# Moving one accumulation behind a reciprocal in the attention loop, and reordering the start of the second attention

## The chip, the cores and the metric

The kernel runs on one core of one Trainium2 chip. The time is the device time of one execution in microseconds (us). The core has TensorE (matmuls, PE in the profile), VectorE (DVE), ScalarE (ACT), GpSimd (POOL) and the queue engine SyncE (SP), each with an instruction stream of its own that runs in program order. They meet through semaphores.

## The reference

The input holds 64 sequences of 23 patches, 1472 tokens in all, model width 512. Two layers are computed:

```python
h = tokenizer(x)                       # layernorm, 1024x512 matmul, layernorm
h = h + L0_attn(layernorm(h))          # gated attention with squared scores
h = h + L0_ffn(layernorm(h))           # 16 experts, top 4, and a shared expert
h = h + L1_attn(layernorm(h))          # rotary softmax attention, 16 heads
h = h + L1_ffn(layernorm(h))           # ternary weights, 8-bit rows
# L0_attn, for each of 8 key heads with 2 query heads each:
a = (q @ k.T / sqrt(128)) ** 2 * exp(gate)   # causal, in one sequence
y = (a @ v) / (sum(a) + 1e-6)
out = y @ Wc + bc
# L1_attn: softmax(rope(q) @ rope(k).T / sqrt(32)) @ v @ Wo
```

Matmuls in full precision are made of three fp16 products (high times high, high times low, low times high), which is what `split3` issues (L935 to L937).

## The kernel before, in words

**The head loop (L0 attention).** A loop runs over the 8 heads (`i`), and inside it four column blocks `c` of 368 tokens are written out. `g = 4i + c` numbers the blocks. For each block TensorE projects q, k and v (`head_project`), forms the scores (L1022), turns v (L1028), issues the output projection of the block before for the output quarters 0 and 1 (`out_proj`), the row sums of the weights (L1038), then `out_proj` for the quarters 2 and 3, and then the product of weights and values (L1049). In block 0 the places of `out_proj` are taken by projections; the output projection of block 3 follows at the end of the head. Each quarter of `out_proj` is six matmuls into one accumulator bank: quarters 0 and 2 use bank 6, quarters 1 and 3 use bank 7. VectorE empties a quarter into the running sum with `accumulate` (L1579). TensorE asks for a bank back with

```python
                for blk in blks:
                    pe.wait_ge(b_acc, free(4 * g + blk))
```

`free(n)` is `n + 1`, and `b_acc` starts at 2 and is raised by each accumulation, so quarter `blk` waits for the accumulation two quarters earlier. On VectorE a block is: the gate, weights `a` (L1605), two accumulations, then a wait for the row sums, the reciprocal (L1611), `a` times the reciprocal (L1612, which L1049 waits for), the low half of the next weights (`unit_a_lo`, L1405, in block 3), two more accumulations, expert weights to be split (`expert_lo`, L1405, in blocks 1 and 3), and the low half of y (L1624), which the next `out_proj` waits for.

**The start of the second attention.** After the experts, 12 row tiles of `h` get their routed sums: `returned(k)` adds four gathered rows for the tiles 0 to 5 (L1842 to L1845), and `shares` on GpSimd adds them by DMA for the tiles 6 to 11 (L539). `total_stats` and `deviations` give mean and variance for a group of three tiles, GpSimd takes the root (`turned_root`, L502), VectorE forms the shift (`group_shift`, L1437), ScalarE norms a tile (`normed`, L624), TensorE turns it (`row_turn_l1`, L930), ScalarE and VectorE take the high and low halves (`high` L629, `low` L1442). Then come per column block `c` the projections (`project`), the rotation (`rotate`, `rotated`, L1887 to L1903), `scores` (L1259, L1264), `centred` (L1912, L1913), the exponential and the weighted sum. Group 0 of tiles is needed for `project(0, ...)`, group 1 for `project(1, ...)`.

Of the kernel before, what the change touches and what calls it, by code (L numbers as in the profile page):

```python
# [41 lines left out]
GT = 3  # L42
# [37 lines left out]
def ready(n):  # L80

    return n + 3
# [65 lines left out]
def build(nc, t, out):  # L148
    ctx = ExitStack()
    with ctx:  # L150
# [341 lines left out]
        def _(pool):  # L492
# [49 lines left out]
            def shares(g, j):  # L542
                for k in range(GT * g, GT * g + GT):
                    share(k, j)
# [21 lines left out]
            def turned_root(g):  # L566
                x = slice(GT * g, GT * g + GT)
                root(rc_ask, 2 + g, rt_in[:, x], rt_out[:, x], rc_done)
# [7 lines left out]
            nc.gpsimd.memset(Fm["qp"][:, :, :, SL:], 0.0).then_inc(f_pad, 1)  # L576
            shares(2, 0)
            shares(2, 1)
            turned_root(1)
            pool.wait_ge(wa_lo, UNITS)  # L580
            nc.gpsimd.memset(st_a[:], 0.0).then_inc(f_pad, 1)
            shares(2, 2)
            shares(2, 3)
            shares(3, 0)
            turned_root(2)
# [330 lines left out]
        def _(pe):  # L916
# [333 lines left out]
            def scores(c):  # L1250

                if c == 0:
                    pe.wait_ge(f_mk, 1)
                if c == 1:
                    pe.wait_ge(f_sb, 1)
                if c > 1:
                    pe.wait_ge(f_lo, 4 * (c - 1))
                for g in range(G4):
                    nc.tensor.matmul(ps[:, 2 + g, 0:CW], identb[:], maskb[:], start=True, stop=False)  # L1259
                pe.wait_ge(f_rope, c + 1)  # L1260
                for s in range(16):
                    for g in range(G4):
                        d = slice(HD * g, HD * (g + 1))
                        ins = nc.tensor.matmul(ps[:, 2 + g, s * SL:(s + 1) * SL], Fm["qp"][d, s].rearrange("p j t -> p (j t)"),  # L1264
                                               Fm["kr"][d, s * SL:(s + 1) * SL], start=False, stop=s == 15)
                ins.then_inc(f_sc, 1)
# [29 lines left out]
            def row_turn_l1(k):  # L1296
                ln_turn(2 * NT + k, k % 2, k % 2)
# [7 lines left out]
            for c in range(CH):  # L1305
                k = GT * (c + 1)
                inner = 0 < c < CH - 1
                for j in range(2, 6):
                    project(c, j)
                    if inner and j == 4:  # L1310
                        row_turn_l1(k)
                if c:
                    turn(c - 1, k if inner else NT - 1)
                if inner:
                    for j in (k + 1, k + 2):
                        pe.wait_ge(f_pe, ready(4 * (c - 1) + 2 + j % 2))
                        row_turn_l1(j)
                if c == 0:
                    for j in range(GT):
                        row_turn_l1(k + j)  # L1320
                scores(c)
                if c + 1 < CH:
                    project(c + 1, 0)
                    project(c + 1, 1)
                if c:
                    weighted(c - 1)
# [59 lines left out]
        def _(dve):  # L1386
# [187 lines left out]
            def accumulate(g, c, blks=range(4)):  # L1574

                for blk in blks:
                    dve.wait_ge(b_wc, 4 * g + blk + 2)
                    acc = big[:, blk, c * CW:(c + 1) * CW]
                    V.scalar_tensor_tensor(acc, ps[:, 6 + blk % 2, 0:CW], 1.0 / (WS * AS), acc, ALU.mult,  # L1579
                                           ALU.add).then_inc(b_acc, 1)  # L1580
# [7 lines left out]
            with dve.Fori(0, HEADS) as i:  # L1588
                order.enter(i, 1 + CH * 2 + 1)
                order(V.tensor_copy(B["LGh"][:], B["LG"][:, ds(i, 1), :].rearrange("p a b -> p (a b)")))  # L1590
                for c in range(CH):
                    g = CH * i + c
                    if c == 0:
                        dve.wait_ge(gr_in, 64 * (i + 1))
                        dve.sem_inc(passed, 1)
                    order(V.tensor_tensor(B["gt"][:], B["gr"][:, 4 * c:4 * c + 4, :],
                                          B["LGh"][:, 4 * c:4 * c + 4].unsqueeze(2).broadcast_to([P, 4, SL]), ALU.subtract))
                    if c == CH - 1:
                        dve.sem_inc(b_gr, 1)
                    V.tensor_tensor(B["gt"][:], B["gt"][:], mask[:].unsqueeze(1).broadcast_to([P, 4, SL]),  # L1600
                                    ALU.add).then_inc(b_g, 1)
                    dve.wait_ge(b_E, g + 1)
                    dve.wait_ge(b_sq, g + 1)

                    V.scalar_tensor_tensor(B["a"][:], B["sq"][:], eps_row[:, 0:1], B["E"][:].unsqueeze(1).broadcast_to([P, REP, AT]),  # L1605
                                           ALU.add, ALU.mult).then_inc(b_a, 1)
                    if c:
                        accumulate(g - 1, c - 1, (0, 1))
                    dve.wait_ge(b_sm, g + 1)
                    dve.sem_inc(passed, 1)  # L1610
                    order(V.reciprocal(B["rs"][:].rearrange("p r x -> p (r x)"), ps[:, 3, REP * AT:2 * REP * AT]))  # L1611
                    V.tensor_tensor(B["a"][:], B["a"][:], B["rs"][:], ALU.mult).then_inc(b_a, 1)  # L1612
                    if c == 0:
                        unit_b_lo(i)
                    if c == CH - 1:
                        unit_a_lo(i + 1)
                    if c:
                        accumulate(g - 1, c - 1, (2, 3))
                    if c % 2:
                        expert_lo(2 * i + c // 2, 0)  # L1620
                        expert_lo(2 * i + c // 2, 1)
                    for x in range(2):
                        dve.wait_ge(b_hi, 2 * g + x + 1)
                        V.tensor_tensor(windows(B["yT_lo"], x), weighted(x), windows(B["yT_hi"], x), ALU.subtract).then_inc(b_lo, 1)  # L1624
                    if c % 2:
                        expert_lo(2 * i + c // 2, 2)
                dve.wait_ge(q_abs, 3 * i + 4)
                order(V.tensor_tensor(asum[:], asum[:], apart[:], ALU.add))
                dve.sem_inc(q_sum, 1)
                accumulate(g, c)  # L1630
                order.leave(HEADS)
# [232 lines left out]
            for v in range(SF + 1 + 4 * LOOPS, VT + 1):  # L1864
# [4 lines left out]
                else:  # L1869
# [5 lines left out]
                    if n == GT:  # L1875
                        deviations(2, 0, GT, rc_ask)
            group_shift(0)
            unit_a_lo(UNITS - 1)
            V.tensor_copy(maskb[:].rearrange("p (h s) -> p h s", s=SL), mask1[:].unsqueeze(1).broadcast_to([P, 16, SL])).then_inc(f_mk, 1)

# [22 lines left out]
                V.tensor_tensor(Fm["qp"][:, :, :, 0:SL], Fm["qraw"][:, 0:4, :].rearrange("p j (s t) -> p s j t", t=SL),  # L1903
                                Fm["qs"][:, 0:4, :].rearrange("p j (s t) -> p s j t", t=SL), ALU.add).then_inc(f_rope, 1)

            def centred(c):

                S = Sc[c % 2]
                dve.wait_ge(f_sc, c + 1)
                src = ps[:, 2:6, 0:CW].rearrange("p g (h s) -> p g h s", s=SL)  # L1910
                mx = Fm["mx"][:].rearrange("p (g h) -> p g h", g=G4)
                order(V.tensor_reduce(mx, src, AX.X, ALU.max))  # L1912
                V.tensor_tensor(S.rearrange("p (g h) s -> p g h s", g=G4), src, mx.unsqueeze(3).broadcast_to([P, G4, 16, SL]),  # L1913
                                ALU.subtract).then_inc(f_sb, 1)

            def weights(c):

# [17 lines left out]
            def low(k):  # L1935
                ln_low(2 * NT + k, k, k % 2)

            low(0)
            low(1)
            returned(GT)  # L1940
            total_stats(GT)
            low(2)
            unit_b_lo(UNITS - 1)
            returned(GT + 1)
            total_stats(GT + 1)
            for c in range(CH):
                k = GT * (c + 1)
                rotate(c, 0)
                rotate(c, 1)
                if c == 0:  # L1950
                    returned(GT + 2)
                    total_stats(GT + 2)
                    deviations(2, GT, 2 * GT, rc_ask)
                if c > 1:
                    y_low(c - 2)
                if c:
                    if c + 1 < CH:
                        group_stats(c + 1)
                        group_shift(c + 1)
                    weights(c - 1)  # L1960
                for j in range(2, 5):
                    rotate(c, j)
                    if j == 2 and 0 < c < CH - 1:
                        low(k)
                rotated(c)
                if 0 < c < CH - 1:
                    low(k + 1)
                    low(k + 2)
                if c == 0:
                    group_shift(1)  # L1970
                    for j in range(GT):
                        low(k + j)
                centred(c)
            y_low(CH - 2)
            dve.wait_ge(wa_hi, UNITS + 1)
            split_lo(wo[1][:].rearrange("p a b -> p (a b)"), wo_st, wo[0][:].rearrange("p a b -> p (a b)"), wa_lo)
# [190 lines left out]
```

## Time and profile before

| what | value |
|---|---|
| median of 3 runs | 1393.95 us (1392.32 to 1395.49) |
| profiled execution, time | 1393.95 us |
| profiled execution, span | 1391.8 us |
| TensorE busy | 1228.5 us, 88% of the span |
| VectorE busy | 864.6 us, 62% |
| ScalarE busy | 613.2 us, 44% |
| GpSimd busy | 231.8 us, 17% |
| mean granted clock of TensorE | 0.939 of full speed |

The span is the time from the first to the last instruction in the trace; 2.15 us of the execution's time lie outside it. The loop over heads covers about 145 to 607 us of the span, the experts about 640 to 1030 us, the second attention about 1040 to 1190 us. The profile names engines and lines; idle time in square brackets stands before an instruction with the instruction that ended it.

### The profile page before, as it was taken

The numbers are of one execution on the slowest core, as the hardware profiler recorded it, in microseconds if no ns is written. First come the engines' busy times: TensorE is split into PE (matmuls) and PEld (weight loads), VectorE is DVE, ScalarE is ACT, GpSimd is POOL, SyncE is SP. The second block draws the span as 40 slices with busy tenths as digits, with TensorE's granted clock in tenths as the row PEclk, the third lists the DMA queues.
The fourth block names the chain that finished last, engine by engine and source line by source line (L and its number), as shares of the span: only waits on it lengthen the run. The fifth ranks groups of instructions, "written<-read, shape, count | busy, mean of one in ns | idle before, by whom it ended". The sixth has DMA issues, their size and how long they took to land.

```text
span 1391.8 us, 30551 instructions
## 1 busy us (share of the span) xinstructions
PE 1228.5 (88%) x10764; PEld 718.6 (52%) x10778; DVE 864.6 (62%) x1767; ACT 613.2 (44%) x1054; POOL 231.8 (17%) x280
## 2 busy tenths in 40 slices
PE   5999899999999999957799999999957885959997
PEld 2447566666666666635344444444524664424443
DVE  5985454655546555488844454554357677778886
ACT  3444444544445444425244444444423332246664
POOL 2220000000000000000123333333258600110000
PEclk9997999999999999986999999999977887989998
DMA  5121452444524435214147767775247700000000
GB/s 196 61 83 49 154 202 109 181 175 162 198 109 181 181 145 210 107 46 185 46 150 251 265 218 279 262 253 183 92 129 135 105 7 2 1 1 16 23 23 27
DMA packets 43277, 180.98 MB, mean 130 GB/s; under 512 B 9172, under 2 KB 10512, under 8 KB 35408
## 3 DMA queue, kind: packets, MB, share of 16 engines
q0 software_dynamic: 19744, 95.41, 20.7%
q1 hardware_dynamic: 20016, 72.15, 14.6%
q10 hardware_dynamic: 3456, 12.58, 2.5%
q8 instruction: 41, 0.67, 0.2%
q14 instruction: 20, 0.16, 0.0%
HBM read 132.39 MB, written 47.73 MB: 129 GB/s over the span
## 4 chain that ended last, share of the span: by engine, by line
PE 52%; DVE 24%; issue 13%; ACT 4%; POOL 2%; DMA 2%; DVEq 1%; another core or an unknown queue 0%; SPq 0%; ACTq 0%; POOLq 0%
PE ps L935 14%; PE ps L937 13%; PE ps L936 13%; DVE rs L1611 2%; PE ps L1049 2%; DVE ff L2043 2%; DVE amf L2050 2%; PE ps L1028 1%; PE ps L1123 1%; PE ps L1376 1%; DVE we_sp L1405 1%; DVE bst L1478 1%; PE ps L1264 1%; ACT vp L682 1%; PE ps L1358 1%
## 5 line engine op out<-in xcount | busy, mean ns | idle before, releaser
L935 PE MATMUL ps<-nT_hi,wa_hi 128*128 128x368 f16 x576 | 189.2, 328 | 11.8 <-DVE wa_lo L1405 7.7
L936 PE MATMUL ps<-nT_lo,wa_hi 128*128 128x368 f16 x576 | 188.8, 328 | 0.0
L937 PE MATMUL ps<-nT_hi,wa_lo 128*128 128x368 f16 x576 | 188.1, 327 | 0.0
L1772 DVE SCALAR_TENSOR_TENSOR nrm<-ps,xg,nrm 128x256 f32<-128x256 f32 x61 | 29.5, 483 | 122.9 <-ACT nrm L749 103.1
L523 POOL DMA_INDIRECT xg<-xrow,idx x61 | 61.2, 1004 | 263.4 <-PE ps L1123 113.8
L935 PE MATMUL ps<-wide,xT 128*128 x244 | 92.7, 380 | 13.8 <-issue 9.3
L1605 DVE SCALAR_TENSOR_TENSOR a<-sq,eps_row,E 128x184 f32<-128x184 f32 x32 | 13.1, 409 | 131.3 <-ACT sq L699 131.3
L1579 DVE SCALAR_TENSOR_TENSOR wide<-ps,wide 128x368 f32<-128x368 f32 x128 | 66.8, 537 | 42.0 <-PE ps L937 42.0
L936 PE MATMUL ps<-wide,xT 128*128 x244 | 92.5, 379 | 0.0
L937 PE MATMUL ps<-wide,xT 128*128 x244 | 92.5, 379 | 0.0
L1358 PE MATMUL ps<-qw,qT 128*128 128x512 bf16 x372 | 85.6, 383 | 4.0 <-DVE ff L2043 2.6
L935 PE MATMUL ps<-yT_hi,wb_hi 128*128 128x368 f16 x256 | 82.9, 324 | 5.9 <-DVE yT_lo L1624 5.1
L936 PE MATMUL ps<-yT_lo,wb_hi 128*128 128x368 f16 x256 | 82.8, 323 | 0.0
L937 PE MATMUL ps<-yT_hi,wb_lo 128*128 128x368 f16 x256 | 82.6, 323 | 0.0
L935 PEld LDWEIGHTS ps<-nT_hi,wa_hi 128*128 128x128 f16 x576 | 57.7, 100 | 47.4 <-issue 16.8
L937 PEld LDWEIGHTS ps<-nT_hi,wa_lo 128*128 128x128 f16 x576 | 57.8, 100 | 36.1 <-issue 4.2
L936 PEld LDWEIGHTS ps<-nT_lo,wa_hi 128*128 128x128 f16 x576 | 57.6, 100 | 32.8 <-issue 3.3
L518 POOL DMA_DIRECT2D wsp<-we_sp x16 | 8.6, 539 | 384.4 <-DVE we_sp L1405 384.4
L502 POOL TENSOR_TENSOR rt_out<-rt_in,neg_half 128x1 f32<-128x1 f32 (+3 forms) x54 | 33.2, 616 | 234.7 <-DVE rt_in L1417 234.7
L751 ACT ACTIVATE hh<-nrm 128x256 f16<-128x256 f32 x73 | 30.4, 416 | 93.0 <-DVE nrm L1772 90.6
L740 ACT ACTIVATE xT<-ps 128x1024 f16<-128x1024 f16 x61 | 62.3, 1023 | 17.0 <-PE ps L1123 10.1
L744 ACT ACTIVATE hT<-ps 128x512 f16<-128x512 f16 x73 | 43.5, 596 | 48.7 <-PE ps L1140 46.3
(317 smaller groups left out, 2893.6 us busy)
## 6 DMA issues: line engine op xcount, KB each, us to landing
we_st<-in_we POOLq DMA_DIRECT2D x16, 1536.0 KB, 6.8
wsp<-we_sp POOLq DMA_DIRECT2D x16, 1536.0 KB, 5.4
wide<-wsp SPq DMA_DIRECT2D x16, 1536.0 KB
yslot<-yt POOLq DMA_DIRECT2D x61, 256.0 KB
wq_st<-in_ffq SPq DMA_DIRECT2D x24, 512.0 KB, 4.5
wq_st<-in_ffq ACTq DMA_DIRECT2D x24, 512.0 KB, 3.5
wide<-in_wa SPq DMA_DIRECT2D x10, 1024.0 KB, 6.9
xt<-in_x SPq DMA_DIRECT2D x12, 512.0 KB, 3.5
```

What stands on the lines that cost most here:

```text
L502: nc.gpsimd.tensor_tensor(dst, src, neg_half[:, 0:src.shape[1]], ALU.pow).then_inc(done, 1)
L523: pool.indirect_dma_start(Q["xg"][:, g % 4, :].bitcast(U32), None, xrow, bass.IndirectOffsetOnAxis(ap=idx[:, g:g + 1], axis=0)).then_inc(x ...
L740: nc.scalar.activation(Q["xT"][:, p].rearrange("p a b -> p (a b)"), ps[:, p, :].bitcast(F16), ACT.Copy).then_inc(m_xe, 1)
L744: nc.scalar.activation(Q["hT"][:, p].rearrange("p a b -> p (a b)"), ps[:, 4 + p, 0:256].bitcast(F16), ACT.Copy).then_inc(m_he, 1)
L751: nc.scalar.activation(Q["hh"][:, p, 0, :], ht, ACT.Copy).then_inc(m_hi, 1)
L935: nc.tensor.matmul(dst, lhs[0], rhs[0], start=start, stop=False)
L936: nc.tensor.matmul(dst, lhs[0], rhs[1], start=False, stop=False)
L937: return nc.tensor.matmul(dst, lhs[1], rhs[0], start=False, stop=stop)
L1049: ins = nc.tensor.matmul(ps[:, 2 + q, 0:REP * AT].rearrange("p (r a s) -> p r a s", r=REP, a=4)[:, :, a, :], B["v1"][w, a, :], B["a"][w, : ...
L1358: ins = nc.tensor.matmul(ps[:, 2 * (f % 2) + q, :], Gm["qT"][:, b, ds(k * P, P)], qw[:, q, b * FF + f * 512:b * FF + (f + 1) * 512], start ...
L1579: V.scalar_tensor_tensor(acc, ps[:, 6 + blk % 2, 0:CW], 1.0 / (WS * AS), acc, ALU.mult, ALU.add).then_inc(b_acc, 1)
L1772: V.scalar_tensor_tensor(ht, ps[:, 2 + p, FI:2 * FI], AS / WS if x is None else xgw[:, x, ds(D + e, 1)], sgt[:, p, :], ALU.mult, ALU.mult) ...
```

## The change

Five places are edited. In the head loop the accumulation of quarter 1 is issued after the reciprocal and the multiplication in the blocks 1, 2 and 3. At the start of the second attention `returned(3)` and its statistics are issued ahead of the low half of the query weights; `returned(5)`, its statistics and the deviations of group 1 are issued after `rotated(0)`; TensorE issues `scores(0)` before it turns the tiles 3 to 5, and VectorE issues `centred(0)` before the low halves of these tiles; GpSimd takes the root of group 1 after `shares(2, 2)` in place of before it.

```diff
@@ gpsimd @@
             shares(2, 0)
             shares(2, 1)
-            turned_root(1)
             pool.wait_ge(wa_lo, UNITS)
             nc.gpsimd.memset(st_a[:], 0.0).then_inc(f_pad, 1)
             shares(2, 2)
+            turned_root(1)
             shares(2, 3)
@@ tensor @@
+                scores(c)
                 if c == 0:
                     for j in range(GT):
                         row_turn_l1(k + j)
-                scores(c)
@@ vector, loop over heads @@
                     if c:
-                        accumulate(g - 1, c - 1, (0, 1))
+                        accumulate(g - 1, c - 1, (0,))
                     dve.wait_ge(b_sm, g + 1)
                     dve.sem_inc(passed, 1)
                     order(V.reciprocal(B["rs"][:].rearrange("p r x -> p (r x)"), ps[:, 3, REP * AT:2 * REP * AT]))
                     V.tensor_tensor(B["a"][:], B["a"][:], B["rs"][:], ALU.mult).then_inc(b_a, 1)
-                    if c == 0:
+                    if c:
+                        accumulate(g - 1, c - 1, (1,))
+                    else:
                         unit_b_lo(i)
                     if c == CH - 1:
                         unit_a_lo(i + 1)
@@ vector, second attention @@
             group_shift(0)
+            returned(GT)
+            total_stats(GT)
             unit_a_lo(UNITS - 1)
...
-            def centred(c):
+            def centred(c, lows=()):
...
+                for k in lows:
+                    low(k)
...
-            low(0)
-            low(1)
-            returned(GT)
-            total_stats(GT)
-            low(2)
+            for k in range(GT):
+                low(k)
...
                 rotate(c, 0)
                 rotate(c, 1)
-                if c == 0:
-                    returned(GT + 2)
-                    total_stats(GT + 2)
-                    deviations(2, GT, 2 * GT, rc_ask)
...
                 if c == 0:
+                    returned(GT + 2)
+                    total_stats(GT + 2)
+                    deviations(2, GT, 2 * GT, rc_ask)
                     group_shift(1)
-                    for j in range(GT):
-                        low(k + j)
-                centred(c)
+                    centred(c, range(k, k + GT))
+                else:
+                    centred(c)
```

## Rows read from the trace of the kernel before

**Rows 1.** The page, part 1: busy time of each engine, share of the span, instructions.
```profile
PE 1228.5 (88%) x10764; PEld 718.6 (52%) x10778; DVE 864.6 (62%) x1767; ACT 613.2 (44%) x1054; POOL 231.8 (17%) x280
```

**Rows 2.** Timeline of TensorE in one head: start us, us, engine, line, operation.
```profile
263.02 0.47 PE L1038 MATMUL ps<-a,blk 128*128 128x184 f32 x2
...
273.37 0.47 PE L1038 MATMUL ps<-a,blk 128*128 128x184 f32 x2
...
274.62 0.32 PE L935 MATMUL ps<-yT_hi,wb_hi 128*128 128x368 f16 x1
...
275.39 0.32 PE L937 MATMUL ps<-yT_hi,wb_lo 128*128 128x368 f16 x1
275.86 1.10 PE L1049 MATMUL ps<-a,v 32*128 32x46 f32 x32
```

**Rows 3.** Timeline of VectorE over the same stretch.
```profile
263.65 1.31 DVE L1611 RECIPROCAL rs<-ps 128x184 f32<-128x184 f32 x1 [2.13 <-PE ps L1038]
...
273.57 0.54 DVE L1579 SCALAR_TENSOR_TENSOR wide<-ps,wide 128x368 f32<-128x368 f32 x1 [0.39 <-PE ps L937]
274.03 1.30 DVE L1611 RECIPROCAL rs<-ps 128x184 f32<-128x184 f32 x1
275.36 0.35 DVE L1612 TENSOR_TENSOR a<-a,rs 128x184 f32<-128x184 f32 x1
275.63 0.98 DVE L1579 SCALAR_TENSOR_TENSOR wide<-ps,wide 128x368 f32<-128x368 f32 x2
```

**Rows 4.** Timeline of TensorE around the end of that head.
```profile
304.07 1.10 PE L1049 MATMUL ps<-a,v 32*128 32x46 f32 x32
306.27 0.33 PE L935 MATMUL ps<-nT_hi,wa_hi 128*128 128x368 f16 x1 [1.10 <-DVE wa_lo L1405]
...
312.22 0.33 PE L935 MATMUL ps<-yT_hi,wb_hi 128*128 128x368 f16 x1
```

**Rows 5.** Timeline of VectorE around the end of that head.
```profile
303.84 2.28 DVE L1405 SCALAR_TENSOR_TENSOR wa_lo<-wide,wa_hi 128x2048 f16<-128x2048 f32 x1
...
311.63 0.54 DVE L1579 SCALAR_TENSOR_TENSOR wide<-ps,wide 128x368 f32<-128x368 f32 x1 [0.23 <-PE ps L937]
```

**Rows 6.** Waits of TensorE, 150 to 600 us: us in total, times, longest.
```profile
PE ps L935 <- DVE wa_lo L1405: 7.7, 7, 1.1
```

**Rows 7.** Two stretches: us, busy PE, PEld, DVE, ACT, POOL, granted clock, DMA.
```profile
306.00:310.00 4.00, 3.73 (x24) 2.27 (x24) 4.00 (x7) 2.52 (x5) 0.00 (x0) 1.00 1.02 346
480.00:484.00 4.00, 3.98 (x15) 2.08 (x16) 4.00 (x7) 2.02 (x4) 0.00 (x0) 0.57 1.00 345
```

**Rows 8.** Timeline of TensorE at the start of the second attention.
```profile
1049.31 0.47 PE L935 MATMUL ps<-nT_hi,wa_hi 128*128 128x368 f16 x1 [4.18 <-DVE nT_lo L1442]
...
1070.18 1.82 PE L930 MATMUL ps<-ident,nrm 128*128 128x128 f32 x8 [3.72 <-ACT nrm L624]
...
1074.75 7.04 PE L1264 MATMUL ps<-kr,qp 32*128 32x23 f32 x128
1081.72 0.49 PE L935 MATMUL ps<-nT_hi,wa_hi 128*128 128x368 f16 x1
```

**Rows 9.** Timeline of VectorE over that stretch.
```profile
1057.56 0.68 DVE L1842 TENSOR_TENSOR wide<-wide 128x512 f32<-128x512 f32 x1
...
1061.70 0.17 DVE L1417 TENSOR_SCALAR rt_in<-mv 128x3 f32<-128x3 f32 x1
...
1067.49 1.68 DVE L1903 TENSOR_TENSOR qp<-qraw,qs 128x1472 f32<-128x1472 f32 x1
1069.10 0.18 DVE L1437 SCALAR_TENSOR_TENSOR nb<-mv,rt_out 128x3 f32<-128x3 f32 x1
...
1074.26 0.69 DVE L1442 TENSOR_TENSOR nT_lo<-ps,nT_hi 128x512 f16<-128x512 f32 x1 [0.71 <-ACT nT_hi L629]
1081.86 1.69 DVE L1912 TENSOR_REDUCE mx<-ps 128x64 f32<-128x1472 f32 x1 [6.91 <-PE ps L1264]
```

**Rows 10.** Timeline of GpSimd over that stretch.
```profile
1072.86 1.55 POOL L539 DMA_INDIRECT h<-yslot,slot  x1 [0.30 <-issue]
```

## The prediction

> **What bounds the kernel now.** I read the page first: TensorE is busy for 88% of the span [rows 1], so in most stages the time is the length of TensorE's stream plus the few places where it waits. The change touches two stages, so I then read the timelines of TensorE and VectorE over one head, and last those of TensorE, VectorE and GpSimd at the start of the second attention. The reader is to see three things in them. First, in block 1 of a head TensorE runs quarter 3 of the output projection from 274.62 us, its last matmul starts at 275.39, and L1049 follows only at 275.86 [rows 2]. At the pitch of those six matmuls (0.77 us over five steps, 0.15 each) it could have started near 275.55; it waits about 0.3 us for L1612 on VectorE, which runs from 275.36 for 0.35 [rows 3]. Second, at the end of a head TensorE waits 1.10 us for the low half of the next weights [rows 4], seven times in the loop [rows 6]. Third, before the first projection of block 1 of the second attention (1081.72) TensorE has run the turned tiles and then scores of 7.04 us [rows 8].
>
> **The accumulation of quarter 1, behind the reciprocal.** What it is to gain is bounded by when the row sums arrive. In block 1 L1038 starts at 273.37 [rows 2] and the reciprocal at 274.03 [rows 3], 0.66 later, right behind the accumulation of quarter 1 (273.57, 0.54 long). In block 0, with no accumulation ahead, the distance is 263.02 [rows 2] to 263.65 [rows 3], 0.63. So the accumulation holds the reciprocal by 0.03 us. The outer bound of this gain is the 0.19 us from the end of L1038 in its record (273.37 + 0.47 = 273.84). I take 0.03.
>
> What it costs is on TensorE. Quarter 3 shares bank 7 with quarter 1, and its count asks for exactly that accumulation: `4g + 4` with 2 given in advance is two real accumulations of the block, quarters 0 and 1. Before, it ended at 273.57 + 0.54 = 274.11 and quarter 3 came to it at 274.62 [rows 2, 3]: 0.5 us of slack, no wait. Now it takes the place of the first accumulation behind L1612, which starts at 275.63 [rows 3], and ends at 276.17. TensorE starts a matmul 0.05 us after the accumulation that it waits for (311.63 + 0.54 = 312.17 in [rows 5], 312.22 in [rows 4]) or 0.15 us after it (303.84 + 2.28 = 306.12 in [rows 5], 306.27 in [rows 4]). So quarter 3 starts at 276.22 to 276.32 in place of 274.62, a stall of 1.6 us. L1049 stands behind quarter 3 in TensorE's order although its own operand is ready: first to last matmul 0.77, then 0.16 to 0.32 to L1049, so 277.15 to 277.41 against 275.86. That is 1.29 to 1.55 us later; I take 1.43, less the 0.03 gained, 1.40. Behind L1049 stand only full projections, which fill TensorE up to the next scores, so nothing gives this back. In the blocks 1 and 2 the stream is TensorE's alone, 16 times in 8 heads: 22.4 us (19 with the larger gain on the reciprocal, 25 at the other end).
>
> In block 3 the same stall falls into time that TensorE spends waiting anyway. L1049 moves from 304.07 to about 305.5 and ends near 306.5, but the next projection started only at 306.27 because of the weights' low half [rows 4]. That operation is itself one accumulation later: 311.63 is the same instruction of 0.54 us [rows 5], and two of them run back to back within 0.98 us, so it adds about 0.45. The projection then starts at about 306.7, and the low half of y and the final output projection move by the same 0.45. VectorE is the later chain here and the rest of the 1.4 is hidden by it. 8 times 0.45 is 3.6 us. Without that cover it would be 8 times 1.4, 11.2. The loop thus pays 22.4 + 3.6 = 26.0 us.
>
> Who else is late: the accumulation of quarter 3 now waits for TensorE until about 277.4, and the split of expert weights and the low half of y move by about 2.3 us behind it in block 1. The next TensorE instruction that waits for it is the next block's scores, over 4 us later, so this costs nothing. The expert DMAs gain slack because the loop is longer.
>
> **The clock.** The granted clock is 1.00 (2.4 GHz) at the end of most heads, but at the same place of one head it was 0.57 over 4 us, between the 2.4 and 1.2 GHz levels [rows 7]; the engine had just waited 1.10 us behind L1049. A fall costs at most 4 x 0.43 = 1.7 us. One of 7 such waits was followed by a fall. There will be 24 pauses of 1.6 us, each broken by a full quarter before L1049, and the 1.10 us waits shrink to about 0.2. By count 24/7 gives 3.4 falls against one now; since the pause and the light L1049 no longer touch I take one more than now: 1.7 us. Ends: one fewer (-1.7) and six more (+10).
>
> **The second attention.** `returned(3)` with its statistics (four additions and one set of statistics) goes ahead of the query weights' low half. Its work doesn't change, only its place. TensorE's first projection, which now waits 4.18 us for a low half until 1049.31 [rows 8], then waits for three low halves behind the weights, with one turn of a tile between; following the durations I get about 1049.9, 0.6 later. `returned(5)` with statistics and deviations, 1057.56 to 1061.87, 4.3 us [rows 9], leaves the path to the rotated operands; 0.6 is lost to the late projection and 0.5 to ScalarE's copies, which VectorE now waits for. So L1903 ends 3.2 us earlier, at 1065.95 in place of 1069.17 [rows 9]. TensorE is free for the scores at 1070.18 - 3.72 = 1066.46 [rows 8], 0.6 later now, so they run 1067.1 to between 1072.6 and 1075.5 and are no longer in front of the turned tiles.
>
> But the path to `project(1, 0)` is another: root of group 1, shift, norm, turns, low halves. VectorE asks for the root at 1065.95 + 4.3, about 1070.2, not at 1061.70 [rows 9]. GpSimd takes it after `shares(2, 2)`, whose last piece ended at 1072.86 + 1.55 = 1074.41 [rows 10]; the root only passes from ahead of these issues to behind them, so both together still end near 1074.4, and the shift follows at about 1075.0 in place of 1069.10. From there to the end of the third low half it was 1074.26 + 0.69 - 1069.10 = 5.85 us [rows 9]. `centred(0)`, 1.69 us for L1912 [rows 9] and as much for L1913, which passes over the same elements, now stands between shift and low halves and holds the first of them by 1.0. The third ends at 1075.0 + 5.85 + 1.0 = 1081.85, and the projection follows at about 1082.0 against 1081.72 [rows 8]. So what the earlier scores win, the later root takes back: I take +0.3 us. The lower end is GpSimd serving the root as soon as it is asked: then `centred(0)` and three low halves end near 1079.4, -2.2. The upper end is a slower GpSimd or scores that last to 1075.5: +1.5. `centred(0)` ends earlier, but the exponential stands behind two copies of `project(1, ...)` on ScalarE, so nobody uses it.
>
> **Sum.** The profiled execution took 1393.95 us (span 1391.8 and 2.15 around it), which is also the median of the runs. 26.0 + 1.7 + 0.3 = 28.0, so 1393.95 + 28.0 = 1422.0 us.
>
> **Rivals.** (1) The clock falls at nearly every stall. One 1.10 us wait did it once [rows 6, 7], and the stalls are longer and more numerous; against it stand six waits without a fall, and that TensorE runs at full density on both sides of the stall. Price: 23 more falls of 1.7 are 39 us, 1393.95 + 26.3 + 39 = 1459 us; with half of them 1440. The Trainium skill (TensorE: Matmul & The Clock Gate, "A second HAM failure mode: psum-queue depth-cycling") tells of a kernel whose short idles between matmul groups, as it cycles through banks, make the clock swing between its levels; by that rule it is this rival, and the trace bears it out for one wait in seven.
>
> (2) The bank does not bind, the other side: TensorE reaches quarter 3 after the accumulation's end. It decides at 276.17 in block 1, so TensorE would have to be 1.55 us later than 274.62 [rows 2], or the count would have to be met by an earlier accumulation. Then only block 3 pays, 8 x 0.45 = 3.6, the reciprocals give 0.5, and with the second attention between -2.2 and +0.3 the time is 1394.9 to 1397.4 us: no more than about the bound of what can be told. For it speaks only that the move shortens VectorE's path to L1049; against it the count in the code.
>
> (3) Part of the stall is hidden: if blocks 1 and 2 were bound by VectorE as block 3 is, they would pay 0.45 each, 24 x 0.45 = 10.8, so 1405 us. Against it: in block 1 TensorE's timeline shows no idle time from L1049 to the next scores.
>
> **How the numbers follow.** The forecast, with up to six more falls, has 0.78: 1415 to 1432 us. Its lower end is 19 + 3.6 - 2.2 and one or no fall saved (1413 to 1415), its upper end 25 + 4 + 1.5 + about 7. Rival 1 has 0.13, rival 2 0.04, rival 3 0.05. The range stays 1415 to 1432, as what lies outside is about 0.2. A change of 0.2% (2.8 us) is about what a measurement of this kernel can tell. Faster needs rival 2 with more gain than I find: 0.02. Same is the rest of rival 2: 0.03. Slower: 0.95.
>
> **What would show it.** In the changed trace: idle time of TensorE of about 1.6 us before the first matmul of quarter 3, ended by L1579, 24 times; L1049 about 1.4 us later after L1038 in the blocks 1 and 2; the wait for the low half of the weights down from 1.10 to about 0.2; a head longer by 3.2 us (2 x 1.4 + 0.45). The first projection of block 1 of the second attention should start as long after the first turned tiles as before, within 1 us. I am wrong if quarter 3 starts without idle time, if the granted clock falls below 1.00 in more than a third of the blocks, or if the second attention moves by more than 2 us.

## The result, and the profile after

| | before | changed |
|---|---|---|
| median | 1393.93 us | 1433.82 us (1432.49 to 1437.41, 4 runs) |
| ratio of the changed kernel | | 1.029, 95% interval 1.0268 to 1.0312 |
| profiled execution | 1393.95 us, span 1391.8 | 1428.67 us, span 1426.5 |
| a second series of the same two kernels | 1393.63 us (23 runs) | 1428.35 us (1423.55 to 1434.06, 5 runs), ratio 1.0253 (1.0223 to 1.0284) |

The change costs 40 us in the first series and 35 in the second. I forecast 1422 us, 1415 to 1432. The direction and the place were right, the size was not.

The page of the changed kernel, part 1, answers to [rows 1]:

```profile
PE 1241.8 (87%) x10777; PEld 717.1 (50%) x10778; DVE 866.0 (61%) x1767; ACT 614.0 (43%) x1054; POOL 230.9 (16%) x280
```

TensorE is busy 13 us longer although it executes the same matmuls, and the span grew by 34.7 us; so TensorE both waits more and works more slowly. The waits of TensorE from 140 to 650 us (us in total, times, longest) answer to [rows 6]:

```profile
PE ps L935 <- DVE wide L1579: 33.9, 24, 1.4
```

That wait is new: 24 times, once for each block that issues an output projection in the loop, 1.4 us each. The wait for the weights' low half, 7.7 us in all before, is gone from the list. The timeline of TensorE in block 1 of a head, answering to [rows 2]:

```profile
283.67 0.47 PE L1038 MATMUL ps<-a,blk 128*128 128x184 f32 x2
...
284.76 0.32 PE L937 MATMUL ps<-yT_hi,wb_lo 128*128 128x368 f16 x1
286.49 0.33 PE L935 MATMUL ps<-yT_hi,wb_hi 128*128 128x368 f16 x1 [1.41 <-DVE wide L1579]
...
287.53 1.10 PE L1049 MATMUL ps<-a,v 32*128 32x46 f32 x32
```

The line at 284.76 is the last matmul of quarter 2. The profile lists 1.41 us of idle time behind it. These matmuls start 0.156 us apart, so counted from where the next one could have started, 284.92, the pause is 1.57 us. From L1038 to the first matmul of quarter 3 are 286.49 - 283.67 = 2.82 us, where [rows 2] had 274.62 - 273.37 = 1.25. From L1038 to L1049 are 3.86 us in place of 2.49, 1.37 more. VectorE over the same stretch, answering to [rows 3]:

```profile
284.30 1.31 DVE L1611 RECIPROCAL rs<-ps 128x184 f32<-128x184 f32 x1 [0.81 <-PE ps L1038]
285.64 0.35 DVE L1612 TENSOR_TENSOR a<-a,rs 128x184 f32<-128x184 f32 x1
285.90 0.98 DVE L1579 SCALAR_TENSOR_TENSOR wide<-ps,wide 128x368 f32<-128x368 f32 x2
```

The accumulation of quarter 1 starts at 285.90, behind L1612, and ends at about 286.44; TensorE starts quarter 3 0.05 us later. At the end of that head, TensorE, answering to [rows 4]:

```profile
317.46 0.33 PE L935 MATMUL ps<-yT_hi,wb_hi 128*128 128x368 f16 x1 [1.41 <-DVE wide L1579]
...
318.50 1.11 PE L1049 MATMUL ps<-a,v 32*128 32x46 f32 x32
319.75 0.33 PE L935 MATMUL ps<-nT_hi,wa_hi 128*128 128x368 f16 x1
```

Quarter 3 waits as in the other blocks, but L1049 is followed by the projection after 1.25 us instead of 2.20.

To see the slower work, the reader takes the distance from one L1038 to the next, 31 distances for 32 blocks. A "fall" is a stretch in which the granted clock is at the 1.2 GHz level. Without one a block of the same kind takes the same to 0.02 us, but for the first block of the first head (10.45 us in both kernels):

| distance, us | before | changed | change |
|---|---|---|---|
| block 0 to 1 | 10.35 | 10.34 | 0 |
| block 1 to 2, and 2 to 3 | 14.11 | 15.48 | +1.37 |
| block 3 to the next head | 19.36 | 19.78 | +0.42 |
| with a fall, blocks 1 and 2 | none | 17.11 to 17.14, 6 times | +1.64 each |
| with a fall, block 3 | 20.67, once | 20.88 to 20.95, 3 times | +1.13 each |

A fall looks like this in the changed kernel's TensorE timeline, block 2 of the first head:

```profile
174.25 0.47 PE L1038 MATMUL ps<-a,blk 128*128 128x184 f32 x2
...
177.08 0.33 PE L935 MATMUL ps<-yT_hi,wb_hi 128*128 128x368 f16 x1 [1.42 <-DVE wide L1579]
...
178.12 1.22 PE L1049 MATMUL ps<-a,v 32*128 32x46 f32 x32
179.27 0.49 PE L935 MATMUL ps<-nT_hi,wa_hi 128*128 128x368 f16 x1
...
180.16 0.51 PE L935 MATMUL ps<-nT_hi,wa_hi 128*128 128x368 f16 x1
```

and as stretches (us, busy PE, PEld, DVE, ACT, POOL, granted clock, DMA share, GB/s) around the fall in the block before that (pause, fall, and behind it), which [rows 7] showed once for the kernel before:

```profile
158.50:159.90 1.40, 0.05 (x1) 0.00 (x0) 1.36 (x4) 1.26 (x1) 0.00 (x0) 1.00 0.00 0
162.00:165.50 3.50, 3.50 (x16) 1.75 (x14) 3.50 (x5) 0.87 (x2) 0.00 (x0) 0.53 0.02 5
167.00:170.00 3.00, 3.00 (x21) 1.90 (x20) 0.00 (x0) 0.96 (x2) 0.00 (x0) 1.00 0.94 393
```

In the pause the clock is still 1.00; L1049 lengthens from 1.10 to 1.17 or 1.22 us, so the clock falls while it runs; the full projection behind it starts at the 1.2 GHz level (0.49 and 0.51 us for a matmul that takes 0.32) and is back at 2.4 GHz some 3 us later.

The distance from the first L1038 to the last grew from 445.41 to 482.25 us, 36.8. Order: 16 x 1.37 + 7 x 0.42 = 24.9. Falls: 9 that cost 13.3, against one of 1.3 before, 12.0 more. Together 36.9.

The second attention, answering to [rows 8], TensorE (the first wait of 4.18 us there is 1.50 us here):

```profile
1085.53 0.47 PE L935 MATMUL ps<-nT_hi,wa_hi 128*128 128x368 f16 x1 [1.50 <-DVE nT_lo L1442]
...
1101.98 0.80 PE L1259 MATMUL ps<-maskb,identb 128*128 128x368 bf16 x4
1102.71 4.50 PE L1264 MATMUL ps<-kr,qp 32*128 32x23 f32 x128
1110.45 1.97 PE L930 MATMUL ps<-ident,nrm 128*128 128x128 f32 x8 [3.25 <-ACT nrm L624]
...
1116.21 0.46 PE L935 MATMUL ps<-nT_hi,wa_hi 128*128 128x368 f16 x1 [1.50 <-DVE nT_lo L1442]
```

[rows 9], VectorE. For the kernel before, the times below are counted from this line of its timeline:

```profile
1040.36 0.16 DVE L1437 SCALAR_TENSOR_TENSOR nb<-mv,rt_out 128x3 f32<-128x3 f32 x1 [1.00 <-POOL rt_out L502]
```

The changed kernel:

```profile
1075.96 0.16 DVE L1437 SCALAR_TENSOR_TENSOR nb<-mv,rt_out 128x3 f32<-128x3 f32 x1 [1.00 <-POOL rt_out L502]
...
1106.42 0.17 DVE L1417 TENSOR_SCALAR rt_in<-mv 128x3 f32<-128x3 f32 x1
1109.39 0.16 DVE L1437 SCALAR_TENSOR_TENSOR nb<-mv,rt_out 128x3 f32<-128x3 f32 x1 [2.80 <-POOL rt_out L502]
...
1115.38 0.69 DVE L1442 TENSOR_TENSOR nT_lo<-ps,nT_hi 128x512 f16<-128x512 f32 x1 [1.26 <-ACT nT_hi L629]
```

and [rows 10], GpSimd:

```profile
1106.90 1.54 POOL L539 DMA_INDIRECT h<-yslot,slot  x1 [0.30 <-issue]
1107.88 1.48 POOL L502 TENSOR_TENSOR rt_out<-rt_in,neg_half 128x3 f32<-128x3 f32 x1
```

Counted from the shift of group 0 (1040.36 before, 1075.96 now), the first projection starts at 9.57 in place of 8.95, the scores are done at 31.25, long before the shift of group 1 at 33.43, and the first projection of block 1 starts at 40.25 in place of 41.36. TensorE waits 3.25 us ahead of the turned tiles for ScalarE, which waits for that shift. The reorder brings 1.1 us there. The loop's 36.8 less 1.1 is 35.7, and the span grew by 34.7; where the last 1.0 us went isn't followed here.

### The profile page after: what moved, and what is told of

Its sections match the earlier page's. It is cut to its first block, busy times and chain, and to the rows that moved or that the text cites. A ratio compares the mean times of both kernels' runs of the same rounds, so it can differ in the third digit from the quotient of the medians.

```text
span 1426.5 us, 30564 instructions
## 1 busy us (share of the span) xinstructions
PE 1241.8 (87%) x10777; PEld 717.1 (50%) x10778; DVE 866.0 (61%) x1767; ACT 614.0 (43%) x1054; POOL 230.9 (16%) x280
## 4 chain that ended last, share of the span: by engine, by line
PE 52%; DVE 25%; issue 12%; ACT 4%; POOL 3%; DVEq 2%; DMA 1%; another core or an unknown queue 0%; SPq 0%; ACTq 0%; POOLq 0%
PE ps L935 14%; PE ps L937 13%; PE ps L936 13%; DVE rs L1611 2%; PE ps L1049 2%; POOL h L539 2%; DVE ff L2045 2%; DVE amf L2052 2%; PE ps L1028 1%; DVE nrm L1774 1%; PE ps L1376 1%; PE ps L1358 1%; DVE bst L1478 1%; PE ps L1123 1%; ACT vp L682 1%
## 5 line engine op out<-in xcount | busy, mean ns | idle before, releaser
L935 PE MATMUL ps<-nT_hi,wa_hi 128*128 128x368 f16 x576 | 195.6, 340 | 3.9 <-DVE nT_lo L1442 3.0
L936 PE MATMUL ps<-nT_lo,wa_hi 128*128 128x368 f16 x576 | 194.4, 338 | 0.0
L937 PE MATMUL ps<-nT_hi,wa_lo 128*128 128x368 f16 x576 | 193.5, 336 | 0.0
L1579 DVE SCALAR_TENSOR_TENSOR wide<-ps,wide 128x368 f32<-128x368 f32 x128 | 66.8, 537 | 46.8 <-PE ps L937 46.8
L1358 PE MATMUL ps<-qw,qT 128*128 128x512 bf16 x384 | 88.8, 386 | 2.6 <-DVE ff L2045 2.6
L935 PEld LDWEIGHTS ps<-nT_hi,wa_hi 128*128 128x128 f16 x576 | 59.2, 103 | 42.7 <-issue 13.4
L936 PEld LDWEIGHTS ps<-nT_lo,wa_hi 128*128 128x128 f16 x576 | 59.2, 103 | 35.7 <-issue 7.7
L719 ACT ACTIVATE yT_hi<-ps 128x368 f16<-128x368 f32 x64 | 27.7, 486 | 88.5 <-PE ps L1049 88.5
```

Of the source, the lines that this page charges most:

```text
L935: nc.tensor.matmul(dst, lhs[0], rhs[0], start=start, stop=False)
L936: nc.tensor.matmul(dst, lhs[0], rhs[1], start=False, stop=False)
L937: return nc.tensor.matmul(dst, lhs[1], rhs[0], start=False, stop=stop)
L1358: ins = nc.tensor.matmul(ps[:, 2 * (f % 2) + q, :], Gm["qT"][:, b, ds(k * P, P)], qw[:, q, b * FF + f * 512:b * FF + (f + 1) * 512], start ...
```

## The experiments

**The head loop's move alone.**

```diff
 kernel before, vector, loop over heads:
-                        accumulate(g - 1, c - 1, (0, 1))
+                        accumulate(g - 1, c - 1, (0,))
...
+                    if c:
+                        accumulate(g - 1, c - 1, (1,))
```

> Only the head loop's accumulation is moved, the second attention is as before. Theory (each stall costs what the trace shows, and the clock falls in a third to a half of the 24 pauses): 16 x 1.38 + 8 x 0.42 = 25.4 us of order and 9 to 13 clock falls of 1.1 to 1.65 us, so 1430 to 1440 us, with 2.8% to 3.1% as the ratio. Rival (a part of the 40 us comes from the second attention): 1422 to 1428 us.

Measured: 1428.19 us (1426.38 to 1430.14), ratio 1.0245 (1.0214 to 1.0276). The blocks are 15.48 and 19.78 us, with 7 falls in the 23 blocks of this kind whose distance can be taken (block 1 to 3 of each head, without the last). One more stands in the first block of the first head, 11.88 us in place of 10.45. The median lies between the bands of the two, 1.8 us below the theory's and 0.2 above the rival's. The second series of the whole change decides, 1428.35 us and a ratio of 1.0253: the loop's move alone carries the loss, to within what these intervals tell. The theory's band was too high; it was taken from the first series, which ran 5 us higher.

**The second attention alone.**

```diff
 changed kernel, vector, loop over heads:
-                        accumulate(g - 1, c - 1, (0,))
+                        accumulate(g - 1, c - 1, (0, 1))
...
-                    if c:
-                        accumulate(g - 1, c - 1, (1,))
```

> Only the second attention is reordered, the head loop is as before. Theory (the trace of the changed kernel: the first projection of block 1 starts 1.1 us earlier against the shift of group 0): 1392 to 1394 us, at most 0.15% faster. Prediction as on record: +0.3 us, 1394.2. Rival (it costs several us unseen in the profiled run): 1397 to 1402 us.

Measured: 1393.09 us against 1393.66, ratio 0.9986 (0.9966 to 1.0005): within the theory's band, and not told from no change. The rival of a hidden cost falls. Its trace keeps the head loop of the kernel before and has one fall at the end of a head (20.69 us) and one in the first block of the first head (11.94).

**Nine matmuls in the pause.**

```diff
 changed kernel, tensor, blocks 1 to 3:
-                        out_proj(g - 1, c - 1, (2, 3))
+                        out_proj(g - 1, c - 1, (2,))
+                        for _ in range(9):
+                            nc.tensor.matmul(ps[:, 0, 0:CW], nT[0][:, 0, 0:P], nT[0][:, 0, 0:CW], start=True, stop=True)
+                        out_proj(g - 1, c - 1, (3,))
```

> The changed kernel with nine more matmuls of 128x368, read by nobody, on TensorE between quarter 2 and quarter 3 in the blocks 1 to 3; at 0.156 us each they take 1.40 us of the 1.57 us pause and depend on nothing that is late. Theory (the excess over the forecast is clock falls): no falls in the loop, blocks of 15.5 us throughout, 1418 to 1421 us, so some 14 us faster than the changed kernel although it does more work. Rival (the stalls themselves are longer in the timed runs, or each added matmul costs time): 1434 us or more.

Measured: 1414.98 us (1413.92 to 1420.45), ratio 1.0167 (1.013 to 1.0204), 13.4 us less than the changed kernel's second series. TensorE's timeline in one block and the whole loop as one stretch:

```profile
235.43 0.47 PE L1038 MATMUL ps<-a,blk 128*128 128x184 f32 x2
...
236.68 1.57 PE L1045 MATMUL ps<-nT_hi 128*128 128x368 f16 x9
238.25 0.33 PE L935 MATMUL ps<-yT_hi,wb_hi 128*128 128x368 f16 x1
...
239.29 1.10 PE L1052 MATMUL ps<-a,v 32*128 32x46 f32 x32
...
150.00:620.00 470.00, 463.73 (x4591) 296.14 (x4590) 244.12 (x413) 210.25 (x364) 16.18 (x30) 1.00 0.41 154
```

The added matmuls fill the pause and quarter 3 follows them at once; L1049 is 239.29 - 235.43 = 3.86 us after L1038, exactly as in the changed kernel. So the order costs the same. But the granted clock is 1.00 over the loop, none of the 23 blocks shows a fall, and the kernel is 13 us faster for doing 216 matmuls more. The theory's band, 1418 to 1421 us, was 3 us too high. Against the kernel before 21.3 us remain. The cost of order is 25.3 (worked out below); less 1.1 for the second attention and 1.3 for the fall that the kernel before had, 22.9 are expected, which the interval holds.

**Quarter 3 in another bank.**

```diff
 changed kernel, tensor, blocks 1 to 3 (accumulate reads bank 1 for them):
-                        out_proj(g - 1, c - 1, (2, 3))
+                        out_proj(g - 1, c - 1, (2,))
+                        pe.wait_ge(b_ev, ready(5 * g + 4))
+                        out_proj(g - 1, c - 1, (3,), bank=1)
...
 the next projection into bank 1:
+                        if j == 1:
+                            pe.wait_ge(b_acc, 4 * g - 2)
```

> The changed kernel, but in the blocks 1 to 3 quarter 3 goes to bank 1, which is free by then, so that it doesn't wait for the accumulation of quarter 1. The order on VectorE stays the changed one. Theory (the wait for bank 7 is the cause): no stall before quarter 3, blocks of 14.1 us, end of head 0.4 us later than before, no more falls than before, 1393 to 1398 us. Rival (the later accumulations on VectorE cost by themselves): 1405 us or more.

With `bank=1`, `out_proj` leaves out its wait for `b_acc`. Measured: 1396.25 us, ratio 1.0011 (0.9989 to 1.0032). TensorE's waits and one block:

```profile
PE ps L935 <- DVE wa_lo L1411: 10.8, 7, 1.5
...
278.82 0.47 PE L1041 MATMUL ps<-a,blk 128*128 128x184 f32 x2
...
281.28 1.10 PE L1054 MATMUL ps<-a,v 32*128 32x46 f32 x32
```

L1579 is no longer among the waits. L1049 (here L1054) is 2.46 us after L1038 (here L1041): 0.03 less than before. All blocks 1 and 2 are 14.08 us and those of block 3 19.78, but for one of 21.10 with a fall behind the wait at the head's end. So the wait for bank 7 is the cause of the stall; the later accumulation by itself gains 0.03 us per block and costs 0.42 at each head's end, where the wait for the weights' low half is back and longer (10.8 us in 7, before 7.7). By the blocks that is 7 x 0.42 - 16 x 0.03 = 2.5 us, and the medians differ by 2.6, in place of 35; the interval doesn't tell it from nothing.

**Four matmuls in the pause.** As with nine, but four.

> The changed kernel with four added matmuls in the pause instead of nine: TensorE works 0.62 us more and then still idles about 0.95 us. The stall is as long as in the changed kernel, only the idle part of it is shorter. Theory (clock falls follow the idle part together with the light L1049): fewer falls than in the changed kernel's 9, I say 0 to 3, so 1415 to 1421 us. Rival (any wait before quarter 3 makes falls, however short): 7 to 12 falls, 1426 to 1434 us.

Measured: 1415.48 us (1412.83 to 1419.35), ratio 1.0153 (1.0125 to 1.0182). TensorE's waits and a block:

```profile
PE ps L935 <- DVE wide L1582: 19.3, 24, 0.9
...
280.62 0.79 PE L1045 MATMUL ps<-nT_hi 128*128 128x368 f16 x4
...
283.23 1.11 PE L1052 MATMUL ps<-a,v 32*128 32x46 f32 x32
...
150.00:610.00 460.00, 435.83 (x4374) 278.54 (x4370) 241.27 (x408) 204.73 (x355) 16.15 (x30) 1.00 0.42 157
```

The waits for the accumulation are still 24, up to 0.9 us long as the profile lists them (1.4 in the changed kernel), L1049 (here L1052) stands where it did, and there is no fall in 23 blocks. A shorter idle part is enough; the rival (any wait) falls.

**Four matmuls behind quarter 3.** The pause stays as it is; the distance between the pause and L1049 grows.

```diff
 changed kernel, tensor, blocks 1 to 3:
                         out_proj(g - 1, c - 1, (2, 3))
+                        for _ in range(4):
+                            nc.tensor.matmul(ps[:, 0, 0:CW], nT[0][:, 0, 0:P], nT[0][:, 0, 0:CW], start=True, stop=True)
```

> The changed kernel with four added matmuls behind quarter 3, ahead of L1049; the idle pause ahead of quarter 3 stays whole. Blocks without a fall become 0.62 us longer, 16.10 us, so 8 to 15 us more in the loop from order alone. Theory A (a fall needs the pause and the light L1049 close together, as the forecast argued): falls vanish, 1425 to 1431 us. Theory B (the pause alone brings the falls): 5 to 10 falls as in the changed kernel, 1436 to 1446 us.

Measured: 1428.5 us (1426.36 to 1431.48), ratio 1.0244 (1.0216 to 1.0272); blocks of 16.11 and 19.85 us, no fall in 23. The granted clock over the whole execution is 0.941 to 0.945 in the four runs, where the changed kernel had 0.928 to 0.937 in its second series.

```profile
287.91 0.33 PE L935 MATMUL ps<-yT_hi,wb_hi 128*128 128x368 f16 x1 [1.41 <-DVE wide L1581]
...
288.86 0.79 PE L1045 MATMUL ps<-nT_hi 128*128 128x368 f16 x4
289.58 1.10 PE L1051 MATMUL ps<-a,v 32*128 32x46 f32 x32
```

The wait ahead of quarter 3 is 1.41 us as in the changed kernel, and still no block of 23 falls. So theory B falls: the pause alone doesn't bring the falls. With 0.93 us of full matmuls between the pause and L1049 (quarter 3 alone) the clock fell in 7 to 9 of 23 blocks, with 1.55 us (quarter 3 and four more) in none. That is what theory A says, but it is not fully shown: no run changed L1049 itself, and the four matmuls also make the blocks 1 and 2 longer by 0.63 us. This kernel pays 16 x 0.63 + 7 x 0.07 = 10.6 us more for order and saves about as much in falls, and so comes out at the changed kernel's time.

**The changed kernel again.**

> The changed kernel itself, once more and with more runs, in one series with the others. Theory (the number of clock falls varies from run to run, each 1.1 to 1.65 us): single times spread over 1424 to 1438 us and the trace shows another number of falls than 9, in other blocks, with every block that has no fall at 15.48 us. Rival (a fixed cost beyond the stalls): every time within 2 us of 1434.

Measured: 1428.35 us, single times from 1423.55 to 1434.06. The profiled execution took 1423.55 us and shows 7 falls (10.1 us) in 23 blocks, in part other blocks than in the first trace, and 15.48 or 19.78 us where none is; the first block of the first head has one more (11.87 us). The number varies from run to run, as the theory says, and the rival of a fixed cost falls. The five runs order by their granted clock, from 1423.55 us at 0.937 to 1434.06 at 0.928.

**The root first.**

```diff
 second attention as changed, head loop as before, gpsimd:
+            turned_root(1)
             pool.wait_ge(wa_lo, UNITS)
             nc.gpsimd.memset(st_a[:], 0.0).then_inc(f_pad, 1)
             shares(2, 2)
-            turned_root(1)
```

> The second attention reordered as in the change, the head loop as before, but GpSimd takes the root of group 1 ahead of the memset and of shares(2, 2), as in the kernel before. Theory (the earlier scores are worth something only if the root comes at once, but GpSimd then idles until it is asked and the later shares slip): first projection of block 1 about 1.8 us earlier than in the run with the root behind, the tiles of group 2 some 4 to 7 us later, 1394 to 1398 us in all. Rival (the root's place doesn't matter): as the attention-only run, 1393.1 us.

Measured: 1390.87 us against 1393.63, ratio 0.9981 (0.9964 to 0.9999). VectorE's timeline with the root behind (the attention-only kernel):

```profile
1071.07 0.17 DVE L1417 TENSOR_SCALAR rt_in<-mv 128x3 f32<-128x3 f32 x1
1074.03 0.16 DVE L1437 SCALAR_TENSOR_TENSOR nb<-mv,rt_out 128x3 f32<-128x3 f32 x1 [2.79 <-POOL rt_out L502]
```

and with the root first:

```profile
1065.77 0.17 DVE L1417 TENSOR_SCALAR rt_in<-mv 128x3 f32<-128x3 f32 x1
1066.94 0.16 DVE L1437 SCALAR_TENSOR_TENSOR nb<-mv,rt_out 128x3 f32<-128x3 f32 x1 [0.99 <-POOL rt_out L502]
...
1084.91 0.69 DVE L1423 BATCH_NORM_STATS2 bst<-h 128x6 f32<-128x512 f32 x1 [1.93 <-DMA h<-yslot,slot]
```

The shift follows the request by 1.17 us in place of 2.96. The first projection of block 1 starts 38.75 us after the shift of group 0, against 40.49: 1.74 earlier, as expected. The other half of the expectation was wrong, and the time is below the theory's band. By the times alone the rival stays possible, as this interval and that of the attention-only kernel overlap; the 1.74 us are read from the traces. The shares of group 2 do slip, and VectorE waits 1.93 us for the last of them, but the shift of group 2 comes no later (52.26 against 52.77), because VectorE reached these statistics only after two rotations in both kernels. The gain is kept.

**Six matmuls in the kernel before, at each head's end.**

```diff
 kernel before, tensor, end of a head:
+                        for _ in range(6):
+                            nc.tensor.matmul(ps[:, 0, 0:CW], nT[0][:, 0, 0:P], nT[0][:, 0, 0:CW], start=True, stop=True)
                         pe.wait_ge(wa_lo, i + 2)
```

> The kernel before with six matmuls, read by nobody, in its own 1.10 us wait for the low half of the next weights at each head's end. Theory: they take away the clock falls there, 1 in 7 heads in the trace and 1.3 us each, so 1391 to 1393.5 us against 1393.7. Rival (the six matmuls delay the projection): up to 1395 us.

Measured: 1391.94 us against 1393.63, ratio 0.9985 (0.997 to 1.0). No fall at a head's end, and block 3 stays at 19.36, so the matmuls delay nothing; the first block of the first head has one (11.89 us). The interval just reaches no change. That the six matmuls keep the clock is not shown: without them the end of a head had a fall once in the kernel before, once in the attention-only kernel and never in the one with the root first, 2 of 21 places, so none in 7 here, and none in 7 in the kernel that follows, can be chance as well.

**Both together.** The second attention with the root first, the head loop's order as before, and the six matmuls.

> The second attention in the changed order but with the root of group 1 first, the head loop's order as before, and six added matmuls in its 1.10 us wait at each head's end: what gained singly, together. Theory: the gains add up, 0.15% and 0.19%, so 1388 to 1391 us where the kernel before has 1393.6. Rival (both are noise): 1393 to 1395 us.

Measured: 1390.16 us against 1393.78, ratio 0.9973 (0.9958 to 0.9989), within the theory's band. It is faster than both kernels, by 0.27% against the one before, and the rival of noise falls for the sum of the two. Whether the two parts add up fully can't be told at this size.

## Why the prediction was wrong

**The stall, right.** Step by step: the count asks for the accumulation of quarter 1, the stall is there 24 times and ended by L1579, L1049 stands behind quarter 3. In blocks 1 and 2 I took 1.40 us net; it is 1.37. In block 3 I took 0.45; it is 0.42. The gain on the reciprocal, 0.03 us, shows alone in the kernel with quarter 3 in bank 1. The loop's cost of order was 26.0 in the forecast and is 16 x 1.37 + 8 x 0.42 = 25.3 (the last head has no next L1038; its final output projection starts 9.09 us after L1038 in place of 8.66, which is the same 0.43). Rivals 2 and 3 fall.

**The clock, the step that failed.** The term "one more than now: 1.7 us" is the one that was mis-sized. In the three traces with the stall whole and no matmuls added (the changed kernel twice, the head loop alone once) 9, 7 and 7 of 23 blocks have a fall, costing 13.3, 10.1 and 10.5 us, where the kernel before had one of 1.3. Less that 1.3, the term should have been 9 to 12 us, and 1393.95 + 25.3 + 9 to 12 - 1 is 1427 to 1430 us, which is where the profiled run, the second series and the head-loop run are. The price of one fall was about right in the blocks 1 and 2 (I had 1.7; it is 1.64) and too high in block 3 (1.13; that VectorE hides the rest is argued, not shown). The number was far too low.

Why it was too low: I argued that the pause and the light L1049 "no longer touch", because a quarter of 0.93 us stands between them. That step is the one that failed. With 0.93 us between them the clock fell in 23 of 69 places; only with the four added matmuls, 1.55 us, did it fall in none of 23. And I took the rate from waits that the profile lists as 1.10 us, while it lists these as 1.41. Even the plain count in the forecast, 24/7 or 3.4 falls, would have been less than half, and it rested on one fall: three traces with the old head loop together have 2 in 21, a lower rate still. The sign that I set for myself, a fall in more than a third of the blocks, lies at what came: 9 of 23 is above a third, 7 of 23 below.

The range had a slip besides. The clock term ends at +10 in its own paragraph, and the upper end of the range took only about 7 of it. With the 10 it is 1393.95 + 25 + 4 + 1.5 + 10 = 1434.5 us, which would have held the measured 1433.8, though only as a total: the falls traced cost up to 12 us more, and the other terms came out below their ends. The lower end's 19 is nearer to 20 as well, 16 x (1.43 - 0.19) = 19.8.

Rival 1, with the Trainium skill (TensorE: Matmul & The Clock Gate, "A second HAM failure mode: psum-queue depth-cycling"), told of a clock that swings between its levels when short idles stand between groups that cycle through banks. The trace agrees with that page of the Trainium skill in kind (granted clock 0.53 over 3.5 us behind such a pause, 1.00 around it). Rival 1 was nearer than its 0.13 says: the swing comes in about a third of the pauses, not in half or nearly all of them.

**The second attention, the sign missed by a little.** I took +0.3 us and the first projection of block 1 shows -1.1, with the reorder alone at 0.9986 of the time (0.9966 to 1.0005), which tells neither sign. The late first projection (+0.6 forecast, +0.62 measured) and the later root were as described. The term that missed is the time of the root: GpSimd ended the issues of `shares(2, 2)` 32.5 us after the shift of group 0 and not 34.05. Of these 1.6 us, 1.0 are the eight gathers ahead of them, which took 12.5 us in place of 13.5 (one of them lasted 3.08 us before, and its longest lasts 2.73 now); whether that is chance from run to run isn't shown. The shift of group 1 came at 33.4 where the forecast has 34.6. The statement that the root's late place takes back what the earlier scores win is borne out: with the root first another 1.74 us come out.

**What stays open.** The first series has a median of 1433.82 us and the second 1428.35 for the same kernel, while the kernel before agrees to 0.3 us. The granted clock over the whole execution was 0.927 to 0.931 in the four timed runs of the first series and 0.934 and 0.937 in the two profiled executions read here. The 5.2 us between the first median and the profiled 1428.67 would be three or four more falls at 1.1 to 1.6 us, an estimate. But no trace shows where these runs lost their clock, so this is argued and not shown.

Which block falls in a given run isn't explained either. The falls aren't independent of each other: in the three traces block 3 had one in all 7 places behind a block 2 with one, and once elsewhere, so "one pause in three" is a mean over clusters. And the first head has falls of its own that the change doesn't make: ahead of its first L1038 TensorE waits 3.0 to 3.8 us in all twelve traces, and in 7 of them the clock falls there, for 1.4 to 1.5 us in five, 3.0 in the kernel with four matmuls behind quarter 3 and 4.4 in the one with bank 1. Part of the spread from run to run can come from this place.

## What to carry to other kernels

When an evacuation is moved behind another operation of its engine, look for the count by which the matmul engine takes that buffer back, and price what stands behind the stalled matmuls in its order; here 0.03 us was won and 1.4 paid in two blocks of each head, 0.42 in a third. A pause of the matmul engine costs its length and, with small matmuls close behind it, a share of clock falls besides: count the pauses, let the range hold a fall in every third of them as this kernel had, and test it by filling the pause with matmuls that nobody reads. A reorder that makes one input early pays only when the other inputs of the same consumer come early too, as the root did here.

## What the runs showed of the hardware that I had not expected

- 216 matmuls that nobody reads made the changed kernel 13 us faster (1414.98 against 1428.35 us); 96 did as much (1415.48).
- TensorE's clock fell from the 2.4 to the 1.2 GHz level behind a pause of about 1.6 us, followed by 0.93 us of full matmuls and the 32 small ones of L1049, in 23 of 69 such places over three traces; with the pause filled but for about 0.95 us, or with 0.62 us more of full matmuls behind quarter 3, in 0 of 46.
- Blocks without a fall repeat within 0.1 us over kernels and runs (15.48, 19.78), so that a fall of 1.1 to 1.6 us can be counted from distances alone.
